# A six-layer decoder block on eight cores: key stacks sent from a second queue, doubled parts, earlier mask and weight loads, and a causal fill by select

**Profiler page.** How to read it: one execution, slowest core, us unless ns; L and a number is a source line. 1 busy time by engine, 2 the same in 40 slices (tenths; PEclk the granted TensorE clock), 3 DMA queues, 4 the chain that set the end, 5 groups by cost and what they waited for, 6 DMA issues and landing times. The chain is left out here.

```text
span 453.6 us, 10038 instructions; the slowest of 8 cores (447.9 to 453.6 us)
## 1 busy us (share of the span) xinstructions
PE 388.9 (86%) x3514; PEld 238.0 (52%) x3514; DVE 345.3 (76%) x1010; ACT 237.6 (52%) x481; POOL 209.3 (46%) x299
## 2 busy tenths in 40 slices
PE   2773585679999889999999889999998988998884
PEld 1441353243545435444445578888886753654443
DVE  5555775889898999898885359999999867756453
ACT  2256763639877786667667624444444404532341
POOL 4358755877247523031302149999999620401001
PEclk9955788799999999999999999999999999999998
DMA  5595635843361312230300054111111102101000
GB/s 145 157 212 102 204 89 138 165 98 111 92 155 52 96 29 59 60 83 9 94 3 25 1 155 112 48 48 54 62 52 46 37 12 71 36 1 35 1 1 12
DMA packets 46480, 33.59 MB, mean 74 GB/s; under 512 B 6840, under 2 KB 42570, under 8 KB 46304
## 3 DMA queue, kind: packets, MB, share of 16 engines
q1 hardware_dynamic: 44544, 32.15, 27.8%
q10 hardware_dynamic: 1888, 0.82, 0.7%
HBM read 21.08 MB, written 0.26 MB: 47 GB/s over the span
## 5 line engine op out<-in xcount | busy, mean ns | idle before, releaser
L1288 DVE CUSTOM_DVE_ANT_0 m_masked<-tail_banks,m_maskq 128x256 bf16<-128x256 f32 x192 | 68.7, 420 | 5.7 <-PE tail_banks L1439 5.1
L1161 ACT ACTIVATE m_E<-tail_banks 128x1024 f32<-128x1024 f32 x64 | 62.1, 1021 | 15.9 <-PE tail_banks L1473 15.7
L587 PE MATMUL tail_banks<-held_c_phi,xT 128*128 128x128 f32 x512 | 62.6, 275 | 0.4 <-PEq L882 0.4
L587 PEld LDWEIGHTS tail_banks<-held_c_phi,xT 128*128 128x128 f32 x512 | 61.1, 192 | 3.1 <-issue 0.6
L365 ACT ACTIVATE c_E<-tail_banks 128x1024 f32<-128x1024 f32 x32 | 32.8, 1024 | 48.8 <-PE tail_banks L473 46.8
L1105 ACT ACTIVATE m_W<-m_W,m_bs 128x128 f32<-128x128 f32 (+1 forms) x128 | 46.3, 445 | 11.0 <-POOL m_W L1019 7.4
L1019 POOL TENSOR_TENSOR m_W<-m_W,m_future 128x256 f32<-128x256 f32 x56 | 39.3, 738 | 16.4 <-DMA m_W<-gates_g_dram 16.4
L327 POOL TENSOR_TENSOR c_half_sum<-c_E 128x512 f32<-128x512 f32 x32 | 40.6, 1270 | 5.5 <-ACT c_E L365 3.1
L404 DVE TENSOR_REDUCE c_M<-tail_banks 128x128 bf16<-128x1024 f32 x32 | 37.4, 1169 | 2.6 <-PE tail_banks L587 2.6
L1473 PE MATMUL tail_banks<-m_maskk,held_identb 128*128 128x512 bf16 x128 | 38.8, 384 | 0.0
L1486 PE MATMUL tail_banks<-m_E,m_bV 128*32 128x256 f32 x512 | 33.2, 384 | 0.4 <-DVE m_mx L1288 0.3
(11 more groups left out here) (314 smaller groups left out, 797.9 us busy)
## 6 DMA issues: line engine op xcount, KB each, us to landing
m_W<-gates_g_dram SPq DMA_DIRECT2D x28, 256.0 KB, 5.4
c_We<-in_c_W SPq DMA_DIRECT2D x16, 256.0 KB, 2.8
m_bq<-m_bparts SPq DMA_DIRECT2D x48, 64.0 KB
m_bk<-m_bparts SPq DMA_DIRECT2D x48, 64.0 KB
m_aq<-m_aparts SPq DMA_DIRECT2D x48, 32.0 KB, 2.8
m_ak<-m_aparts SPq DMA_DIRECT2D x48, 32.0 KB, 2.4
xT<-in_xT SPq DMA_DIRECT2D x4, 256.0 KB, 7.5
x_all<-in_x SPq DMA_DIRECT2D x1, 1024.0 KB, 9.3
```

Of the source, the lines that this page charges most:

```text
L587: return pe.matmul(self.L[u % 3][:, b * P:(b + 1) * P], xT[:, b, tt * P:(tt + 1) * P], phi[:, c * P:(c + 1) * P], start=b % 4 == 0, stop=T ...
L1161: act.activation(E[:, (2 * g + kt) % 4, :, :], Sc[:, i, :].rearrange("p (j q) -> p j q", j=GJ), ACT.Exp, scale=SCALE).then_inc(pair_free[i ...
L1288: ins = dve.tensor_tensor_reduce(masked[:, at, c, :], src[:, c * S:(c + 1) * S], maskq[:, qt], 1.0, -3e38, ALU.add, ALU.max, mx[:, qt, col ...
```

**Starting point.**

| what | value |
| --- | --- |
| median of 3 runs | 455.82 us (455.79 to 457.79) |
| the profiled execution, its own time | 455.63 us |
| its span on the slowest core (core 6) | 453.6 us |
| spans of the 8 cores | 447.9 to 453.6 us |
| PE, DVE, ACT, POOL busy over the span | 86%, 76%, 52%, 46% |

**Task.**

```python
def step(carry, inp):                       # first mixer, one token, D = 128, 8 heads
    C, n, m = carry
    q_t, k_t, v_t, i_t, f_t = inp
    m_new = jnp.maximum(f_t + m, i_t)
    f_act = jnp.exp(f_t + m - m_new)
    i_act = jnp.exp(i_t - m_new)
    C = f_act[..., None, None] * C + i_act[..., None, None] * (k_t[..., :, None] * v_t[..., None, :])
    n = f_act[..., None] * n + i_act[..., None] * k_t
    num = jnp.einsum('bhk,bhkv->bhv', q_t * qk_scale, C)
    denom = jnp.maximum(jnp.abs(jnp.einsum('bhk,bhk->bh', q_t * qk_scale, n)), jnp.exp(-m_new)) + 1e-06
...
# second mixer: x attends to ctx_1024
score = jnp.einsum('bhqd,bhkd->bhqk', q, kk) / jnp.sqrt(jnp.float32(HD))
score = jnp.where(mask == 0, -jnp.inf, score)
weights = jax.nn.softmax(score, axis=-1)
...
x = _layernorm(x + _L0_attn_ref(x, ...), axis=-1)
x = _layernorm(x + _L0_xattn_ref(x, ctx_1024, ctx_1024, mask_1x1xSxS2_ik0, ...), axis=-1)
x = _layernorm(x + _L0_ffn_ref(x, ...), axis=-1)     # softmax over the batch axis
...
```

**Modification.** For batch 0 the six DMAs of the key stack are issued by ScalarE (`send_k`) instead of SyncE. `aparts` gets two buffers, so that ScalarE's copy of a batch's projections waits for the sends of the batch two before it instead of those of the last one. The loads of the second mixer (mask and five weight arrays) move in SyncE's order from behind the gate broadcasts of batches 1 and 2 to right behind batch 0's sends; the three mask conversions on DVE get places of their own. The context's load is split from the sends of the rows of ones. The causal fill of W is done by GpSimd's `affine_select`, four heads at a time, instead of an addition of `future`, two heads at a time. Apart from the new and moved entries, PLACES keeps its order.

```diff
-    "g.scan0": (9,), "g.clear0": (10,), ... "g.masks0": (37,), ... "g.loads0": (64,), ... "g.context0": (129,),
+    "a.send_k0": (9,), "a.send_k1": (10,), "a.send_k2": (11,), "g.scan0": (12,), "g.clear0": (13,), ...
+    "g.loads0": (21,), ... "g.masks0": (41,), "g.masks1": (42,), "g.masks2": (43,), ...
+    "g.context0": (134,), "g.context1": (135,),
...
+    A_SHARED = 1
-        aparts = sc.sb("aparts", [P, PARTS, S], BF16)
+        aparts = sc.sb("aparts", [P, 2, PARTS, S], BF16)
...
                 def contexts(b, n):
-                    sp.dma_start(ctxT[:], w["ctxT"].rearrange("b d n -> d b n")).then_inc(ctx_in, 16)
+                    if n == 0:
+                        sp.dma_start(ctxT[:], w["ctxT"].rearrange("b d n -> d b n")).then_inc(ctx_in, 16)
+                        return
                     sp.wait_ge(b_zeroed, 1 + 2 * NB)
...
-                    for which, dst, rows in (("q", aq, slice(0, HALF)), ("k", ak, slice(HALF, P))):
-                        spread_part(sp, aparts[rows], dst[b % 2], which, n, a_stack_in[b % 2])
+                    spread_part(sp, aparts[0:HALF, b % 2], aq[b % 2], "q", n, a_stack_in[b % 2])
+                    if b >= A_SHARED:
+                        spread_part(sp, aparts[HALF:P, b % 2], ak[b % 2], "k", n, a_stack_in[b % 2])
...
                     dst, src = ((slice(S, S + P), slice(P, S)), (slice(0, P), slice(0, P)))[n]
-                    for hs in (slice(2 * i, 2 * i + 2) for i in range(NH // 2)):
-                        ins = pool.tensor_tensor(W[b % NW][:, hs, dst], W[b % NW][:, hs, src],
-                                                 future[:, 0:P].unsqueeze(1).broadcast_to([P, 2, P]), ALU.add)
+                    for hs in (slice(GJ * i, GJ * i + GJ) for i in range(NH // GJ)):
+                        ins = pool.affine_select(W[b % NW][:, hs, dst], W[b % NW][:, hs, src], [[0, GJ], [1, P]],
+                                                 ALU.is_ge, BIG, 0, -1)
...
                     need(act, a_parts_done, b)
-                    if b:
-                        act.wait_ge(a_stack_in[(b - 1) % 2], A_SENT * ((b - 1) // 2 + 1))
+                    if b >= 2:
+                        act.wait_ge(a_stack_in[b % 2], A_SENT * (b // 2))
...
+                def send_k(b, n):
+
+                    if n == 0:
+                        act.wait_ge(zeroed, 4)
+                        settle(act, spare)
+                    act.wait_ge((a_first, a_middle, a_parts_done)[n], b + 1)
+                    spread_part(act, aparts[HALF:P, b % 2], ak[b % 2], "k", n, a_stack_in[b % 2])
...
                 def masks_of_b(b, n):
-                    held.wait(dve, "b")
-                    for dst, n in ((maskq[:], 0), (maskk[:, :, 0, :], 1), (maskk[:, :, 1, :], 1)):
-                        dve.tensor_scalar(dst, mask32[:, n], 0, -BIG, ALU.is_equal, ALU.mult).then_inc(masks, 1)
-                    dve.wait_ge(masks, 3)
+                    if n == 0:
+                        held.wait(dve, "b")
+                    dst, which = ((maskq[:], 0), (maskk[:, :, 0, :], 1), (maskk[:, :, 1, :], 1))[n]
+                    dve.tensor_scalar(dst, mask32[:, which], 0, -BIG, ALU.is_equal, ALU.mult).then_inc(masks, 1)
+                    dve.wait_ge(masks, n + 1)
...
-                        pe.wait_ge(masks, 3)          # in the second mixer's maxima of a batch
+                        pe.wait_ge(masks, 1)
```

More of the change, by code:

```diff
@@ L984, in split_a @@
                         settle(pool, spare)
-                        pool.tensor_tensor(azu[:, :], az[:, :], aparts[:, 0, :], ALU.subtract)\
+                        pool.tensor_tensor(azu[:, :], az[:, :], aparts[:, b % 2, 0, :], ALU.subtract)\
                             .then_inc(a_rest, 1)
@@ L988, in split_a @@
                         pool.wait_ge(a_middle, b + 1)
-                        pool.tensor_tensor(aparts[:, 2, :], azu[:, :], aparts[:, 1, :], ALU.subtract)\
+                        pool.tensor_tensor(aparts[:, b % 2, 2, :], azu[:, :], aparts[:, b % 2, 1, :], ALU.subtract)\
                             .then_inc(a_parts_done, 1)
@@ L1064, in qk_a @@
                     need(act, a_parts_done, b)
-                    if b:
-                        act.wait_ge(a_stack_in[(b - 1) % 2], A_SENT * ((b - 1) // 2 + 1))
+                    if b >= 2:
+                        act.wait_ge(a_stack_in[b % 2], A_SENT * (b // 2))
                     settle(act, spare)
                     act.activation(az[:, :], src[:, 0:S], ACT.Copy)
-                    act.activation(aparts[:, 0, :], src[:, 0:S], ACT.Copy).then_inc(done, 1)
+                    act.activation(aparts[:, b % 2, 0, :], src[:, 0:S], ACT.Copy).then_inc(done, 1)
                     wait_bank_free(act, "a.qk", b)
@@ L1075, in split_a @@
                         act.wait_ge(a_rest, b + 1)
-                        act.activation(aparts[:, 1, :], azu[:, :], ACT.Copy).then_inc(a_middle, 1)
+                        act.activation(aparts[:, b % 2, 1, :], azu[:, :], ACT.Copy).then_inc(a_middle, 1)
+                def send_k(b, n):
[4 more added lines that the diff above has]
+                    spread_part(act, aparts[HALF:P, b % 2], ak[b % 2], "k", n, a_stack_in[b % 2])
                 def split_b(b, n):
@@ L1172, in _ @@
                 walk({"g.scan": lambda b, n: gates.tanh(act), "a.qk": qk_a, "a.values": values_a, "a.decay": decay,
-                      "a.outputs": outputs_a, "a.turn": turn_a,
+                      "a.outputs": outputs_a, "a.turn": turn_a, "a.send_k": send_k,
                       "a.split": split_a, "b.split": split_b,
```

**Outcome.** The kernel now needs 0.74% less time.

The changed kernel takes 453.23 us in the median, and the ratio of its time to that of the kernel before is 0.9926, with a 95% interval of 0.9905 to 0.9947. On the 455.82 us of before that is a gain of 3.4 us (455.82 times 0.0074). A ratio compares the executions in the chip's faster state alone, the medians are of all executions, so the two need not divide to the same number: the kernel before, timed beside the changed one, had a median of 456.80 us. The profiled execution took 453.76 us, with a span of 451.9 us on its slowest core and 451.4 us on core 6, the core whose rows are shown unless another is named. From the third layer's first projection on nothing moved: in the mean of the eight cores that projection starts at 257.6 us before and 256.8 us after (so the mixers fill the first 257 us and not 247), and the mean span less that start is 192.7 us before and 192.8 us after.

A forecast was written before the change was run, and what follows sets the result against it. The prediction took the mixers' ramp to be bound by waits on SyncE's queue, no engine full. From 2 us certain and up to 5 it counted 4.3: 455.8 - 4.3 = 451.5 us, range 447.5 to 456.0.

The forecast's parts named there:

- The bound: Ramp of the mixers: no engine is full; a chain of waits on SyncE's queue, whose loss shifts everything behind it.
- The cost of the select: GpSimd's causal fill: four selects over 512 elements each cost about the same as eight additions, 5 us; the chain stays.
- contrary case: GpSimd's fill: a select costing twice an addition per element makes it 11 us, giving 459 us; slower by over 0.5%: 0.10.
- The stacks 5.0 us sooner: SyncE's queue: loads fall where it otherwise waits, six key sends leave it; batch 1's stacks come 5.0 us sooner.
- VectorE's 2 us: DVE: masks waited 6.71 us for loads ahead of batch 0's normalisation; moving the loads gives about 2 us.
- ScalarE's 1.96 us: ScalarE: its wait of 1.96 us for batch 1's sends goes with the second buffer.
- The sum: Whole kernel: 4.3 us gained, 455.8 to 451.5 us; 2 us for certain, up to 5 with SyncE's later work.

**Why the prediction was right in its sum and wrong in its parts.**

The main cause of the 3.4 us is the select on GpSimd; the early mask helps it in the traces, and by how much the time gains from that is not settled. With the select undone and all else kept, the kernel took 0.999 (0.9971 to 1.0009) of the time before, against 0.9926 (0.9905 to 0.9947) with it. The select alone, in the kernel before, gave 0.9973 (0.995 to 0.9996), and with the early loads, but without key sends on ScalarE and with ScalarE's old wait, 0.9948 (0.9925 to 0.9971). The three kernels without the whole change were timed beside each other, the whole change in other sessions, in which the kernel before was 0.4 to 0.7% slower (456.80 and 458.03 us against 454.88); so that the select gains is shown among the three by themselves, and that it gains more in company leans on the comparison across sessions. VectorE's first normalisation stands behind two waits at once, the mask's loads and the chain of fill, decay and output copy, and it starts when the later of them ends. The early loads alone shorten the wait that is not last any more: VectorE's idle time of 6.7 us just moves on to the next operation. The select also shortens the fills of the six later batches, and no run divides the gain between them and batch 1's.

- **The bound.** The prediction said that the ramp of the first 100 us is bound by waits and no engine is full there. That held as far as the traces go: from the third layer's start to the end the mean span is 192.7 us before and 192.8 after, so what the change moved lies ahead of it. That it lies in the first 100 us, and not in the rest of the mixers, was not measured apart.
- **The cost of the select.** This is the step that failed. The prediction took four selects of 512 elements to cost about as much as eight additions of 256, 5 us a batch, and so left this chain where it was. They take 2.4 us: 0.60 us each from start to start (2.39 us for four) against 0.69 for an addition (5.52 for eight), that is 1.2 ns an element against 2.7. On core 6 that took 3.1 us out of the path from the gates' broadcasts to the decay. The step that the prediction held for neutral carries the gain, and its contrary case, a select of twice an addition's cost per element and a time of 459 us, was out by a factor of more than four.
- **Why it is cheaper.** No run here separates the causes; the addition reads two tensors and the select one. The Trainium skill (GPSIMD Engine Reference, section 3.1, Elementwise — side-by-side cycle accounting) says that the two inputs of a GpSimd operation take turns at one read port and puts an addition at about 2.6 cycles an element, and the loop bodies that it tells of beside it at 1.03 to about 1.8. At that section's 1.2 GHz this makes, as an estimate, 2.2 ns for the addition and 0.9 to 1.5 ns for the others. The trace agrees in the order, 2.7 ns for the addition against 1.2 for the select, and has the addition above the estimate; the measured durations decide.
- **The stacks 5.0 us sooner.** This failed too. The prediction had batch 1's stacks of queries and keys come 5.0 us sooner, once the loads and the key sends had left SyncE's queue ahead of them. SyncE's sends of batch 1 began 2.9 us sooner (28.52 against 31.42 us), not 5.0, the last of them was issued 2.5 us sooner and landed 3.8 us after its issue instead of 1.9, and PE's scores on them started 0.6 us sooner. The prediction had the loads fill a stretch in which SyncE waits, and that is so, but they also fill the DMA engines: the store of the gates, which those waits are for, landed 5.1 us after its issue instead of 1.7, and the broadcasts behind it were issued 2.65 us later. With the loads put back the store landed in 1.7 us again.
- **VectorE's 2 us.** The prediction had the early masks bring batch 0's normalisation forward by about 2 us. The size was near (3.7 us on core 6, 2.5 in the mean of the cores), the reason was the smaller part of it. Without the select the normalisation starts at 40.2 us in the mean, as late as before (39.9), for all that its mask is there 5 us sooner; with the select alone, and the mask late, it starts at 37.9, and with both at 37.4. The start of this one operation does not measure the gain in time either: 37.9 went with 0.9973 and 37.4 with 0.9926.
- **ScalarE's 1.96 us.** The prediction had this wait for batch 1's sends go with the second buffer of the parts. ScalarE's third copy of a projection does start sooner, at 37.8 us against 40.3 in the mean of the cores, but not thanks to the second buffer in the main: with the old wait and the key sends on SyncE back in place it started at 38.2. The second buffer and the key sends together moved the time by less than the runs resolve.
- **The sum.** 4.3 us were forecast and 3.4 came. The 4.3 is no sum of terms: the prediction had 2 us for certain and up to 5, and took a number between them. The gain that it expected of the stacks and of ScalarE's wait stayed out for the most part, and the one that it had put at nothing, the fill, came in their place. So the time is near by luck, and the account behind it is wrong.

Where the rest of GpSimd's 22.2 us went is seen in its waits. List of waits of core 6 from 20 to 104 us (us in total, times, longest), before the change:

```profile
POOL m_W L1019 <- DMA m_W<-gates_g_dram: 12.9, 4, 5.2
ACT m_W L1105 <- POOL m_W L1019: 7.4, 3, 4.6
```

The same list after the change:

```profile
POOL m_W L1024 <- DMA m_W<-gates_g_dram: 21.0, 5, 6.7
ACT m_W L1118 <- POOL m_W L1024: 2.6, 2, 2.4
```

ScalarE waits 4.8 us less for GpSimd, and GpSimd waits 8.1 us more for the gates' broadcasts: with shorter fills it is ready for the next one sooner, and the first broadcasts are issued 2.65 us later. This speaks for the DMAs that feed the fill as the next limit of the ramp; no run tested it. A second loss comes later. The second mixer's first projection is copied 2.8 us sooner in the mean (54.9 against 57.7), its first scores start only 0.6 us sooner in that trace and 1.7 in a second one. Between them SyncE issues the sends of batch 3: on core 6 they ran from 50.51 to 60.16 us, 9.65 us, against 53.74 to 62.09 before, 8.35 us. What stretches them was not tried and stays open.

What stays open is the share of the early loads. With the loads put back behind the gates' broadcasts the kernel gave 0.9971 (0.9946 to 0.9996), which just touches the whole change's interval and overlaps that of the kernel with select and early loads but the old sends (0.9925 to 0.9971), timed beside it; the traces show what they give to the mask and what they take from the gates, and the runs do not size the difference.

**What to carry to other kernels.**

Before a replaced instruction is counted as costing the same because it covers the same elements, time it: here four selects took 2.4 us where eight additions had taken 5.5, and the fill stood between a DMA and the copy that the next engine needed. Where an operation waits behind two chains, shortening one gives at most the distance to the other, so ask which wait comes next and by how much. And a load moved to a stretch where its issuing queue idles is not free if a small transfer that others wait for is in flight then: look at the DMA share of that stretch, and at what lands there.

**What the runs showed of the hardware.**

- On core 6, GpSimd's `affine_select` over 128 partitions by 512 fp32 elements took 634 ns in the median (631 to 817), an addition over 128 by 256 took 729 (717 to 911).
- The store of the gates (128 KB) landed 1.7 us after its issue on core 6 before the change, where the DMA engines were busy 0.22 of the time from 17 to 23 us, and 5.1 us after it, with 0.8 MB of loads issued shortly before and a share of 0.92; in the mean of the cores the broadcasts that wait for it followed its issue by 2.3 to 2.8 us in the kernels without early loads and by 4.1 to 5.3 us in those with them.
- ScalarE's issuing of six DMAs of 32 KB took 6.1 us on core 7 of the changed kernel, and 8.0 us on a core of the kernel without the select, where the gates' tanh behind it then started only when the issuing ended. Timeline of that core, 5:

```profile
8.93 8.03 ACTq L692 DMA_DIRECT2D m_ak<-m_aparts  x6
17.01 0.63 ACT L649 ACTIVATE gates_gate<-gates_pre 128x512 f32<-128x512 f32 x1 [7.75 <-issue]
```
